# Turning P and Q by VectorE blocks and SBUF transfers in place of TensorE transposes

**Trace summary.** The page is one execution under the profiler, slowest core; times in us unless marked ns, Lnnn a source line. Parts: engine busy times, 40 slices in busy tenths (PEclk is TensorE's granted clock), DMA queues, the critical chain, the costliest instruction groups (busy, mean ns, idle before and its releaser), DMA issues.

```text
span 1151.8 us, 20130 instructions
## 1 busy us (share of the span) xinstructions
PE 1123.9 (98%) x5817; PEld 962.3 (84%) x5817; DVE 837.1 (73%) x1691; ACT 552.3 (48%) x1058; POOL 532.0 (46%) x1047
## 2 busy tenths in 40 slices
PE   8999999999999999999999999999999999999992
PEld 7878888888888888888888888888888888888882
DVE  4477777777777778777777777777777777787665
ACT  4342445544444554444555444455454455544434
POOL 1033554454554445455445455444545544454531
PEclk9999999999999999999999999999999999999996
DMA  9342354423455433345443345544334554321334
GB/s 231 64 107 41 65 138 129 124 72 104 122 137 137 128 106 88 89 137 137 132 133 91 83 108 137 137 128 109 102 80 129 137 137 128 99 92 58 101 92 146
DMA packets 118974, 129.90 MB, mean 113 GB/s; under 512 B 10528, under 2 KB 76192, under 8 KB 118944
## 3 DMA queue, kind: packets, MB, share of 16 engines
q1 hardware_dynamic: 55584, 98.06, 29.4%
q10 hardware_dynamic: 63360, 31.46, 13.0%
HBM read 95.75 MB, written 33.74 MB: 112 GB/s over the span
## 4 chain that ended last, share of the span: by engine, by line
PE 94%; DVE 1%; POOL 1%; issue 1%; DMA 1%; ACT 1%; SPq 0%; DVEq 0%; POOLq 0%; ACTq 0%
PE ring L331 46%; PE ring L350 10%; PE ring L352 10%; PE ring L351 10%; PE gram_ps L363 5%; PE gram_ps L365 5%; PE gram_ps L364 5%; PE turq_ps L384 1%; PE turn_ps L384 1%; DMA wg_raw<-in_L_gnn_W_grav 1%; PE gram_ps L331 1%; DVE t_lo L706 0%; PE turn_ps L331 0%; ACT wo_raw L614 0%; POOL wl_raw L1107 0%
## 5 line engine op out<-in xcount | busy, mean ns | idle before, releaser
L1118 POOL TENSOR_TENSOR xt_lo<-xt_whole,xt_hi 128x512 fp32r<-128x512 f32 x128 | 162.1, 1303 | 366.9 <-ACT xt_hi L527 366.9
L331 PE MATMUL ring<-xt_hi,u_hi 128*128 128x512 f32 x640 | 249.0, 389 | 0.0
L331 PE MATMUL ring<-xt_lo,u_hi 128*128 128x512 f32 x640 | 249.0, 389 | 0.0
L331 PE MATMUL ring<-xt_hi,u_lo 128*128 128x512 f32 x640 | 249.0, 389 | 0.0
L527 ACT ACTIVATE t_hi<-ring 128x512 fp32r<-128x512 f32 x256 | 153.1, 598 | 182.9 <-PE ring L331 175.9
L706 DVE TENSOR_TENSOR t_lo<-ring,t_hi 128x512 fp32r<-128x512 f32 x256 | 172.3, 685 | 93.1 <-ACT t_hi L527 91.6
L350 PE MATMUL ring<-wvo_hi,xt_hi 128*128 128x512 f32 x512 | 205.8, 402 | 0.0
L527 ACT ACTIVATE v_hi<-ring 128x512 fp32r<-128x512 f32 x128 | 76.5, 598 | 261.8 <-PE ring L352 260.4
L352 PE MATMUL ring<-wvo_hi,xt_lo 128*128 128x512 f32 x512 | 200.0, 391 | 0.0
L351 PE MATMUL ring<-wvo_lo,xt_hi 128*128 128x512 f32 x512 | 199.5, 390 | 0.0
L363 PE MATMUL gram_ps<-t_hi,xt_hi 128*128 128x256 f32 x512 | 144.9, 283 | 1.5 <-DVE t_lo L706 1.5
(11 more groups left out here) (144 smaller groups left out, 1906.8 us busy)
## 6 DMA issues: line engine op xcount, KB each, us to landing
x_blocks<-in_x ACTq DMA_DIRECT2D x120, 256.0 KB, 7.4
wo_raw<-in_x SPq DMA_DIRECT2D x64, 256.0 KB, 6.7
wv_raw<-in_x SPq DMA_DIRECT2D x64, 256.0 KB, 6.4
out_y<-wo_raw SPq DMA_DIRECT2D x64, 256.0 KB, 5.0
out_y<-wv_raw SPq DMA_DIRECT2D x64, 256.0 KB, 4.9
wl_raw<-coef_dram SPq DMA_DIRECT2D x31, 512.0 KB, 4.3
wg_raw<-scale_dram SPq DMA_DIRECT2D x31, 256.0 KB, 3.1
x_blocks<-in_x SPq DMA_DIRECT2D x8, 256.0 KB, 11.5
```

The source lines that it names most:

```text
L331: last = nc.tensor.matmul(out, lhsT, rhs, start=(n == 0), stop=(n == len(pairs) - 1))
L1118: nc.gpsimd.tensor_tensor(xt_lo[parity][:, :, b], xt_whole[b][:], xt_hi[parity][:, :, b].bitcast(F32), ALU.subtract).then_inc(xt_lo_made, 1)
```

**Starting point.**

| what | us |
|---|---|
| time, median of 3 | 1152.42 |
| the profiled execution's own time | 1153.62 |
| its span in the profile | 1151.8 |
| TensorE matmul busy (5817 instructions) | 1123.9 (98%) |
| all of TensorE's waits for other engines, summed | 12.0 |
| VectorE busy | 837.1 (73%) |
| ScalarE busy | 552.3 (48%) |
| GpSimd busy | 532.0 (46%) |
| transposes of P, 128x128, x132 with the last group's extra ones, busy | 19.7 |
| transposes of Q, 128x128, x128, busy | 19.2 |
| one VectorE operation of 128x512: copy, sum or subtract | 0.68 to 0.69 |
| one VectorE block transpose of 128x512 | 0.70 |
| one x_nodes load of 256 KB, issue to landing | 6.4 to 6.7 |
| one x_blocks load of 256 KB on ScalarE's queue, issue to landing | 7.4 |
| granted TensorE clock, mean | 0.99 |

**Computes.**

```python
# h = x: 128 graphs of 128 nodes with 512 features; causal_mask = adj (128 x 128)
z_l, z_g, v = h @ W_lang.T, h @ W_grav.T, h @ W_V.T
zn  = z_l / max(norm(z_l), EPS)
A_l = max(zn @ zn.T, 0) * not_eye
d2  = max(sq + sq.T - 2 * (z_g @ z_g.T), 0)         # sq: row sums of z_g * z_g
A_g = exp(-d2 / (2 * sigma**2)) * not_eye
K   = w * row_stochastic(A_l * mask) + (1 - w) * row_stochastic(A_g * mask)
x   = layernorm(x + (K @ v) @ W_O.T)
```

**Patch.** P is no longer copied and Q no longer transposed on TensorE. VectorE transposes the 32 by 32 blocks of P straight out of `gram_ps` (two graphs at a time) and those of Q out of SBUF into `block_turned`; 16 transfers from SBUF to SBUF, issued by SyncE, put block (i, j) where (j, i) has to be; `add_s` and `add_d` read the result. The order on VectorE, GpSimd and SyncE is rearranged, `x_blocks` has one buffer in place of two, and the last group keeps the transposes on TensorE. The core of the diff:

```diff
-        x_blocks = [sb(f"x_blocks{i}", [P, GB * C, P]) for i in range(2)]
+        x_blocks = sb("x_blocks", [P, GB * C, P])
+        block_turned = sb("block_turned", [P, C, A * GB, Q])
+        whole_turned = sb("whole_turned", [P, C, A * GB, Q])
...
+            def turn_over(g):
+                sp.wait_ge(turned_blocks, 3 * (g + 1))
+                for i in range(C):
+                    for j in range(C):
+                        sp.dma_start(whole_turned[j * Q:(j + 1) * Q, i], block_turned[i * Q:(i + 1) * Q, j])\
+                            .then_inc(turn_loaded, 16)
...
                 if g is not LAST:
+                    turn_over(g)
                     scale_to_rows(g)
...
                     value(g, parity, b)
-                    if b == 0:
-                        turn_p(g, before == 0)
-                    if b == 1:
-                        turn_q(g, before == 0)
+                    if b == 0 and last:
+                        pe.wait_ge(pl_copied, 2)
+                        turn(p_l, turn_ps, turned_p)
+                    if b == 1 and last:
+                        pe.wait_ge(q_made, g + 1)
+                        turn(q_g, turq_ps, turned_q)
...
+            def turn_blocks_p(g, half):
+                graphs = slice(2 * half, 2 * half + 2)
+                nc.vector.transpose(block_turned[:, :, graphs].rearrange("p j b r -> p b j r"),
+                                    by_blocks(gram_ps[:, graphs, 0])).then_inc(turned_blocks, 1)
...
+            def turn_blocks_q(g):
+                dve.wait_ge(q_made, g + 1)
+                nc.vector.transpose(block_turned[:, :, GB:].rearrange("p j b r -> p b j r"), by_blocks(q_g))\
+                    .then_inc(turned_blocks, 1)
...
             def add_s(g):
-                dve.wait_ge(turned_p, g + 1)
-                nc.vector.tensor_tensor(s_l[:], turn_ps[:], p_l[:], ALU.add).then_inc(s_made, 1)
+                dve.wait_ge(turn_loaded, 16 * C * C * (g + 1))
+                nc.vector.tensor_tensor(by_blocks(s_l[:]), by_blocks(gram_ps[:, :, 0]),
+                                        whole_turned[:, :, :GB].rearrange("p i b r -> p b i r"), ALU.add)\
+                    .then_inc(s_made, 1)
...
# ScalarE: one load ahead into the single x_blocks, after the turns of the group before
-                act.wait_ge(xt_turned, GB * (g - 1))
+                act.wait_ge(xt_turned, GB * g)
...
# ScalarE: exp_g behind the last split_v
-                split_v(g, parity, 2)
-                exp_g(g)
-                split_v(g, parity, 3)
+                split_v(g, parity, 2)
+                split_v(g, parity, 3)
+                exp_g(g)
...
# VectorE, iteration
                 mask_diagonal(g, 0)
+                turn_blocks_p(g, 0)
                 mask_diagonal(g, 1)
+                turn_blocks_p(g, 1)
                 diagonal(g)
                 make_q(g)
+                turn_blocks_q(g)
                 if before == 2:
                     layernorm_start(g - DEPTH)
                 split_v(g, parity, 0)
-                add_s(g)
                 if ahead:
-                    turn_x(g + AHEAD, parity, 0)
+                    turn_x(g + AHEAD, 0)
                 turn_scale(g, not before)
                 split_v(g, parity, 1)
+                if ahead:
+                    turn_x(g + AHEAD, 1)
+                split_v(g, parity, 2)
+                add_s(g)
                 add_d(g, before)
                 mask_l(g)
-                if ahead:
-                    turn_x(g + AHEAD, parity, 1)
-                split_v(g, parity, 2)
+                split_v(g, parity, 3)
                 if before:
                     sum_k(g - 1)
                 edges_g(g)
-                split_v(g, parity, 3)
                 edges_lt(g, before)
                 edges_gt(g)
...
# GpSimd, iteration
                 node_scale(g)
-                scale_s(g)
                 if before:
                     scale_edges(g - 1)
                 if before == 2:
                     layernorm_factors(g - DEPTH, first=g is DEPTH)
+                scale_s(g)
```

More of the change, by code:

```diff
@@ L145, in attention_layernorm @@
         scale_rows = in_wg[:, GB * N:2 * GB * N].rearrange("p (b n) -> p b n", b=GB)
-        p_l = in_wg[:, 2 * GB * N:3 * GB * N].rearrange("p (b n) -> p b n", b=GB)
+        p_l = xt_whole[0][:]
         q_g = in_wg[:, 3 * GB * N:4 * GB * N].rearrange("p (b n) -> p b n", b=GB)
@@ L189, in attention_layernorm @@
         x_loaded = [[sem(f"x_loaded{i}_{b}") for b in range(GB)] for i in range(2)]
-        blocks_loaded = [[sem(f"blocks_loaded{i}_{q}") for q in range(P // Q)] for i in range(2)]
+        blocks_loaded = [sem(f"blocks_loaded{q}") for q in range(P // Q)]
         y_stored = [sem(f"y_stored{b}") for b in range(GB)]
@@ L199, in attention_layernorm @@
         resid_made = sem("resid_made")
+        turned_blocks, turn_loaded = sem("turned_blocks"), sem("turn_loaded")
         pl_copied, diag_masked, diag_made, q_made = sem("pl_copied"), sem("diag_masked"), sem("diag_made"), sem("q_made")
@@ L234, in _, with blocks_of @@
         def _(sp):
-            def blocks_of(parity, x_group):
+            def blocks_of(x_group):
                 for q in range(P // Q):
-                    sp.dma_start(x_blocks[parity][q * Q:(q + 1) * Q],
+                    sp.dma_start(x_blocks[q * Q:(q + 1) * Q],
                                  x_group[:, :, q * P:(q + 1) * P].rearrange("b (j p) d -> p (b j) d", p=Q))\
-                        .then_inc(blocks_loaded[parity][q], 16)
+                        .then_inc(blocks_loaded[q], 16)
             for k in range(C):
@@ L244, in _ @@
             sp.dma_start(wg_raw[:], by_rows(w_grav)).then_inc(wg_loaded, 16)
-            blocks_of(0, x[0:GB])
+            blocks_of(x[0:GB])
             sp.dma_start(wo_raw[:], by_rows(w_o)).then_inc(wo_loaded, 16)
@@ L250, in _ @@
             sp.dma_start(scalars[:, 1:2], log_sigma.partition_broadcast(P)).then_inc(sigma_loaded, 16)
-            blocks_of(1, x[GB:2 * GB])
+            sp.wait_ge(xt_turned, GB)
+            blocks_of(x[GB:2 * GB])
             sp.wait_ge(wot_made, C)
@@ L467, in aggregates @@
                     aggregate(g, parity, b)
[L469 to L481, removed]
             def iteration(g, parity, before=2, last=False):
                 if before:
-                    pe.wait_ge(pl_copied, 2 * g)
+                    pe.wait_ge(s_made, g)
                     pe.wait_ge(q_made, g)
@@ L561, in split_wot, with load_blocks @@
                 hi_of(wot_hi[:, k], ring[k][:]).then_inc(wot_hi_made, 1)
-            def load_blocks(g, parity, x_group):
-                act.wait_ge(xt_turned, GB * (g - 1))
+            def load_blocks(g, x_group):
+                act.wait_ge(xt_turned, GB * g)
                 for q in range(P // Q):
-                    act.dma_start(x_blocks[parity][q * Q:(q + 1) * Q],
+                    act.dma_start(x_blocks[q * Q:(q + 1) * Q],
                                   x_group[:, :, q * P:(q + 1) * P].rearrange("b (j p) d -> p (b j) d", p=Q))\
-                        .then_inc(blocks_loaded[parity][q], 16)
+                        .then_inc(blocks_loaded[q], 16)
             split_w(wl_hi, wl_raw)
@@ L589, in _ @@
                 split_t(0, t)
-            load_blocks(AHEAD, 0, x[AHEAD * GB:(AHEAD + 1) * GB])
+            load_blocks(AHEAD, x[AHEAD * GB:(AHEAD + 1) * GB])
             for d in range(C):
@@ L598, in copy_pl @@
                 act.wait_ge(diag_masked, 2 * g + half + 1)
+                act.wait_ge(xt_lo_made, GB * NG)
                 nc.scalar.activation(p_l[:, graphs], gram_ps[:, graphs, 0], ACT.Copy).then_inc(pl_copied, 1)
@@ L606, in split_k @@
                 if last:
-                    act.wait_ge(turned_q, g + 2)
+                    act.wait_ge(turned_q, 2)
                 else:
@@ L634, in iteration @@
                 if before == 2:
[L635 to L641, removed]
+                    for b in range(GB):
+                        centre(g - DEPTH, parity, b)
                 if not before:
@@ L645, in iteration @@
                         split_x(1, 1, b)
-                    load_blocks(AHEAD + 1, 1, x[(AHEAD + 1) * GB:(AHEAD + 2) * GB])
                 split_v(g, parity, 0)
@@ L662, in iteration @@
                 if x_next is not None:
-                    load_blocks(g + 2 * AHEAD, parity, x_next)
+                    load_blocks(g + AHEAD + 1, x_next)
             x_pairs = x.rearrange("(i q b) n d -> i q b n d", q=2, b=GB)
@@ L692, in _ @@
             for g in range(HEAD):
-                iteration(g, g % 2, before=min(g, 2), x_next=x[(g + 2 * AHEAD) * GB:(g + 2 * AHEAD + 1) * GB])
+                iteration(g, g % 2, before=min(g, 2), x_next=x[(g + AHEAD + 1) * GB:(g + AHEAD + 2) * GB])
             with act.Fori(HEAD // 2, HEAD // 2 + ROUNDS) as i:
-                iteration(2 * i, 0, x_next=x_pairs[i + 2, 0])
-                iteration(2 * i + 1, 1, x_next=x_pairs[i + 2, 1])
```

(65 more changed lines are left out.)

**Predicted.** TensorE, busy 98% of the span, was taken to bound the kernel: 1152.4 less 27 us for the transposes gives 1125.5, plus an estimated 2 us for stalls in part of the groups, 1127.5 us, range 1122 to 1150.

**Effect.** The edit cost 14.7% of the run time.

The changed kernel takes 1322.43 us, the median of 4 runs (1320.01 to 1324.07), beside 1152.73 us before (1151.43 to 1153.23): a ratio of 1.147, with a 95% interval of 1.145 to 1.149. The kernel became 170 us slower. The profiled execution spans 1321.2 us at a mean granted TensorE clock of 0.955 (before: 0.99).

The account below looks back on a forecast made before the run.

Parts of the forecast that it names:

- What leaves TensorE's stream leaves the time: TensorE, every group: removing two sets of four transposes saves 0.87 us a group, 27 us over 31, unless a new wait replaces it.
- Sixteen issues at 0.32 us, 5.1 us: SyncE's queue, after the blocks are turned at about 604: sixteen transfer issues at 0.32 us each take 5.1 us.
- 2 us from the last issue to landing: Transfers, each group: the last block lands perhaps 2 us after the issues, near 611.
- Nine operations in 5.8 us behind the landing: VectorE, from the landing to the end of the first low part of t: nine operations, some 5.8 us, to about 617.
- Spare time well under 1 us: Ring buffer 0, freed about 617, wanted by TensorE at 617.5: spare time shrinks from about 2.5 us, but should just do.
- The way in which it would be slower: Transfers queue behind x_nodes loads or issue at 0.55 us; TensorE waits about 3.3 us a group, about 1228 us; slower 0.13.
- The single x_blocks buffer and the start-up as small risks: x_blocks must be filled about 7.4 us after issue, is read some 10 us after; start-up order hardly changes.

**Why the prediction was wrong.**

The prediction was 1127.5 us (1122 to 1150), faster with a chance of 0.84; 1322.4 us was measured. The main cause: sixteen transfers of 32 KB, issued one after another by SyncE, take 10.04 us to issue, so that the last block lands 11.3 us after the blocks are turned. VectorE, which works in order, stands before the sum of P until then, and everything that TensorE needs from it comes late. With one transfer of the same 512 KB (which copies the blocks and leaves out the exchange of the four quarters of the partitions) the kernel took 1137.0 us, 185 us less.

- **What leaves TensorE's stream leaves the time: right.** The transposes were to give 0.87 us a group, 27 us in all. With the issues reduced to one and GpSimd's two products made for one graph of four, the groups follow at 32.98 us where they had followed at 33.91: 0.93 us a group, and 1123.3 us beside 1152.35.
- **Sixteen issues at 0.32 us, 5.1 us: wrong, and this is the step that failed.** The 0.32 us was taken from four transfers of 0.5 KB out of SBUF to DRAM. The new ones, between partitions of SBUF, follow each other at 0.63 us. With half the bytes an issue took the same 0.59 us (the median) and the kernel 1319.0 us; so the price does not follow the bytes, and another kind of transfer has another price. The sum of P (`add_s`) came 4.6 us after the projections started, where 0.3 us had been forecast. That 0.32 us is no fixed price could be seen in the kernel before, in the loads of `x_blocks`, also into 32 partitions, that ScalarE issues (start, duration; 256 KB each). Why these differ was not tried:

```profile
626.09 0.32 ACTq L567 DMA_DIRECT2D x_blocks<-in_x  x1
...
626.57 0.56 ACTq L567 DMA_DIRECT2D x_blocks<-in_x  x1
...
627.28 0.94 ACTq L567 DMA_DIRECT2D x_blocks<-in_x  x1
...
628.37 1.58 ACTq L567 DMA_DIRECT2D x_blocks<-in_x  x1
```

- **2 us from the last issue to landing: right** (1.9 us, the median of all).
- **Nine operations in 5.8 us behind the landing: 1.7 us short.** They took 7.5 us (622.39 to 629.89). The mask of P took 1.53 us where it had taken 0.90 before, and that of the scaled sum 1.78, not 0.68, while GpSimd multiplied beside them. With three quarters of GpSimd's two products left out, the two masks took 0.89 and 0.68 us and the kernel 1264.3 us, 58 us less.
- **Spare time well under 1 us: about right, and therefore fatal.** TensorE wants ring buffer 0, which the first low part of t frees, 6.8 us after the projections start and gets it 12.1 us after. 4.3 us from the issues (4.6 less 0.3) and 1.7 us from the longer operations, less some 0.7 us to spare, make the 5.3 us. A group of the kernel before less its transposes, 33.04 us, and 5.3 give 38.3 us, and every other group shows 38.4. The others take 40.0, since matmuls behind the second wait run at a lower granted clock (0.77 in a stretch of 2.7 us and 0.64 in the next 3.0); 1.6 us in half of the 31 groups is some 25 us of the 170. That part was not in the prediction at all.
- **The way in which it would be slower** was named, for a slower outcome at a chance of 0.13: transfers queued behind the loads of x, or issued at 0.55 us each, 1228 us. The place of the stall was right, its size was not: 0.63 us is more than 0.55, and the longer operations and the clock were left out. The queue behind the loads had no part: in groups with no such load ahead the issues took 10.0 us as well.
- **The single x_blocks buffer and the start-up as small risks: right.** VectorE waited 8.4 us for x_blocks in the whole run, and the first group's diagonal is at 57.8 us, before at 60.3.

Three explanations fell or shrank. That TensorE's largest wait, 78 us for the fourth value's low part, was the fault of that operation's place behind the wait: with it moved ahead, the kernel took 1336.2 us, since TensorE then waited 135.6 us for the next link of the same chain, the first low part of t. That moving 512 KB was slow: in one issue they cost 185 us less, and each of the sixteen landed 1.9 us after its issue. That two queues mend it: with eight of the sixteen issued by ScalarE the kernel took 1184.6 us, 138 us back, but still 2.8% slower than before (2.5 to 3.0%), as ScalarE made no high parts for 6.09 us while it issued, and TensorE still waited 47.4 us.

The Trainium skill, "DMA: Bandwidth & Descriptors", section "Issuing engines are not separate DMA queues", says that issuing from several engines saves only the time to initiate the transfers, usually small beside the transfer itself. That the time to initiate is what a second engine saves agrees with this case (138 us back with two); but here it was the large part, 10.04 us for sixteen against 1.9 us from an issue to landing. The same page of the Trainium skill, section "Rules for kernel authors", asks to coalesce many small transfers, as under 64 KB one pays mostly overhead. The trace agrees: the single 512 KB transfer took 0.48 us to issue and landed in 4.5 us, where sixteen of 32 KB took 11.3 us together.

**What to carry to other kernels.**

Cost a series of transfers by instructions first: take the price of one issue from a transfer of the same kind between the same memories, multiply, and add one landing; if only another kind is in the profile, carry the price as a range (here it was double) and see whether the forecast stands at its upper end. When an engine that works in order is given a wait, compare the end of the whole chain behind it, with the other engines that will now run beside it, against the time at which the bottleneck wants its result, and treat a spare time below the error of the sum as no spare time. A set of TensorE transposes that costs the bottleneck 0.43 us can be cheaper than a detour of 11 us that takes no time of the bottleneck, when something that it needs waits for the landing.

**What the runs showed of the hardware.**

- One issue of a 32-partition transfer within SBUF took 0.59 us of SyncE (the median), 0.63 from start to start, whether it carried 16 or 32 KB; a 128-partition one of 512 KB took 0.48 us, and landed in 2.9 to 4.9 us. Two engines issued side by side without slowing each other much (4.99 us for eight on SyncE, 5.32 on ScalarE, against 10.04 for sixteen on one).
- A VectorE operation with both inputs in SBUF took 1.5 to 1.8 us beside a GpSimd product, against 0.68 without (0.90 for the mask of P). One with an input in PSUM kept its time: the low part at 613.31 took 0.65 us inside GpSimd's 613.31 to 615.86. The Trainium skill, "SBUF — State Buffer", section "SBUF: two separate sides", tells of a port pair that VectorE with two SBUF inputs and GpSimd take in turn, each for a whole instruction. The rows agree: VectorE's 623.60 to 625.13 begins inside GpSimd's 623.16 to 624.58 and lasts 0.55 us beyond it.
- With the fourth low part made ahead of the wait, TensorE's granted clock was 0.50 for 6.0 us behind a wait of 4.55 us, the lower of its two levels (1.2 and 2.4 GHz), with matmuls starting 0.43 us apart in place of 0.23. In the changed kernel, with the same late landing but six matmuls between two shorter waits, the mean over the run was 0.955 in place of 0.928.
